# Asking for x's chunks further ahead, and summing them two batches before they are centred

## What was changed

The sum of a chunk moves from ahead of the second batch's low part to behind the first batch's. ACT's preparation and DVE's low part of x move from the second batch to the third. Chunks 1 and 2 of x are queued earlier among the first eight batches, and chunk c + 3 is asked for behind the load that follows the first batch of chunk c.

```diff
     def new_x(n):
         c = n // (2 * PER_CHUNK) + 1
-        return c if n % (2 * PER_CHUNK) == 1 and c < CHUNKS else None
+        return c if n % (2 * PER_CHUNK) == 0 and c < CHUNKS else None
...
             load_x(0)
-            for n in range(4):
+            load_adj(0)
+            load_x(1)
+            for n in range(1, 6):
                 load_adj(n)
-            load_x(1)
-            for n in range(4, RING):
+            load_x(2)
+            for n in range(6, RING):
                 load_adj(n)
...
             for n in range(TOTAL):
-                if new_x(n) and new_x(n) + 1 < CHUNKS:
-                    load_x(new_x(n) + 1)
                 if n + RING < TOTAL:
                     sp.wait_ge(multiplied, n + 1)
                     load_adj(n + RING)
+                if n % (2 * PER_CHUNK) == 0 and n // (2 * PER_CHUNK) + 3 < CHUNKS:
+                    load_x(n // (2 * PER_CHUNK) + 3)
...
             for n in range(TOTAL):      # DVE
+                lower(n)
                 if new_x(n):
                     sum_x(new_x(n))
-                lower(n)
-                if new_x(n):
-                    low_of_x(new_x(n))
+                if n > 1 and new_x(n - 2):
+                    low_of_x(new_x(n - 2))
                 beside(n)
...
             for n in range(TOTAL):      # ACT
                 heighten(n)
-                if new_x(n):
-                    prepare(new_x(n))
+                if n > 1 and new_x(n - 2):
+                    prepare(new_x(n - 2))
                 beside(n)
```

## The program it belongs to

```python
def _L0_gnn_ref(x, adj, h):
    return (1.0 - ALPHA) * (adj @ x) + ALPHA * h
def _L1_gnn_ref(values, adjacency, W, b):
    fc_sc = values @ W + b
    d = jnp.sum(adjacency, axis=1)
    d_inv_sqrt = 1.0 / (jnp.sqrt(d) + OVERFLOW_MARGIN)
    laplacian = adjacency * d_inv_sqrt[:, None] * d_inv_sqrt[None, :]
    return laplacian @ fc_sc
x = _layernorm(x + _L0_gnn_ref(x, adj, L0_gnn_h), axis=-1)
x = _layernorm(x + _L1_gnn_ref(x, adj, L1_gnn_W, L1_gnn_b), axis=-1)
```

## Baseline

| what | value |
|---|---|
| median of 3 runs | 1529.09 us |
| profiled execution | 1528.09 us, span 1526.0 us |
| busy, share of the span | PE 96%, DVE 70%, ACT 59% |
| first matmul starts | 11.81 us |
| ACT copies row pair 0's first sums out | 120.83 us |
| PE busy in stretches from 0 to 140 us | 0 to 10: none; 10 to 30: 14.15 us; 30 to 40: 7.16; 60 to 80: 15.38; 90 to 110: 16.88; the other stretches of ten full |
| PE waits for ACT's high part, 0 to 140 us | 26.4 us in 7 waits, the longest 11.8 us |
| matmul groups with the high part, PE unstalled | start at 50.35, 53.07, 55.79 us |
| DMA in 10 to 25 us | 417, 433, 421 GB/s in stretches of 5 us |
| granted clock of PE | 0.68 in 25 to 30 us, 0.73 in 40 to 50 us, 1.00 in 50 to 90 us |

### Its profile

One profiled execution on the slowest core, in us unless ns is written; L12 is line 12 of the kernel. 1 busy time (PEld: TensorE's weight loads), 2 busy tenths in 40 slices (PEclk: granted clock), 3 DMA queues, 4 the chain that ended last, 5 costly groups with the idle time before them and its releaser, 6 DMA issues.

```text
span 1526.0 us, 16316 instructions
## 1 busy us (share of the span) xinstructions
PE 1460.0 (96%) x6464; PEld 1201.4 (79%) x6464; DVE 1065.8 (70%) x1009; ACT 899.6 (59%) x947; POOL 44.3 (3%) x88
## 2 busy tenths in 40 slices
PE   5989999999999999999999999999999999997875
PEld 4768888888888888888888888888888888886664
DVE  5889977767676666555676766657666756987775
ACT  6787856656555555444565565545555545765655
POOL 0000000000000000000000000000000000000000
PEclk9999999999999999999999999999999999998988
DMA  9999988887887877666798888978887888997871
GB/s 372 351 336 371 373 304 309 320 289 280 296 282 251 283 243 251 228 242 234 238 337 278 325 295 283 332 256 294 304 285 257 303 273 307 389 386 298 313 273 42
DMA packets 65515, 445.80 MB, mean 292 GB/s; under 512 B 7840, under 2 KB 8096, under 8 KB 14240
## 3 DMA queue, kind: packets, MB, share of 16 engines
q1 hardware_dynamic: 59040, 423.78, 77.2%
q0 software_dynamic: 6400, 20.98, 3.6%
HBM read 434.24 MB, written 10.49 MB: 291 GB/s over the span
## 4 chain that ended last, share of the span: by engine, by line
PE 86%; ACT 5%; DVE 5%; issue 2%; DMA 1%; ACTq 0%; SPq 0%; POOLq 0%; POOL 0%; DVEq 0%
PE acc L764 56%; PE acc L773 28%; ACT high L540 3%; DVE low L383 3%; DMA x_raw<-in_x_dram 1%; PE nat L808 1%; ACT normed L608 1%; DVE bn L408 1%; ACT x_raw L527 1%; PE nat L782 0%; PE side L800 0%; DVE acc_sb L465 0%; ACT std L600 0%; DVE x_sum L370 0%; DVE acc L412 0%
## 5 line engine op out<-in xcount | busy, mean ns | idle before, releaser
L383 DVE TENSOR_TENSOR low<-adj_in,high 128x2048 fp32r<-128x2048 f32 x400 | 910.5, 2288 | 363.4 <-ACT high L540 359.8
L540 ACT CAST high<-adj_in 128x2048 fp32r<-128x2048 f32 x400 | 759.6, 1917 | 364.4 <-PE acc L764 279.4
L764 PE MATMUL acc<-high,x_split 128*128 128x512 f32 x2304 | 645.0, 399 | 47.3 <-ACT high L540 47.3
L764 PEld LDWEIGHTS acc<-high,x_split 128*128 128x128 f32 x2304 | 438.1, 192 | 143.8 <-issue 36.4
L764 PE MATMUL acc<-high,y_split 128*128 128x512 f32 x1792 | 501.4, 392 | 1.2 <-ACT high L540 1.2
L764 PEld LDWEIGHTS acc<-high,y_split 128*128 128x128 f32 x1792 | 336.5, 189 | 71.8 <-issue 2.0
L773 PE MATMUL acc<-low,x_split 128*128 128x512 f32 x1152 | 367.5, 394 | 0.0
L773 PE MATMUL acc<-low,y_split 128*128 128x512 f32 x896 | 294.8, 390 | 0.0
L773 PEld LDWEIGHTS acc<-low,x_split 128*128 128x128 f32 x1152 | 220.0, 191 | 47.0
L773 PEld LDWEIGHTS acc<-low,y_split 128*128 128x128 f32 x896 | 168.7, 188 | 35.4
L547 ACT ACTIVATE acc_sb<-acc,by_row 128x512 f32<-128x512 f32 x16 | 11.0, 688 | 56.2 <-PE acc L773 56.2
(11 more groups left out here) (58 smaller groups left out, 311.0 us busy)
## 6 DMA issues: line engine op xcount, KB each, us to landing
adj_in<-in_adj_dram SPq DMA_DIRECT2D x400, 1024.0 KB, 5.5
part_scratch<-normed POOLq DMA_DIRECT2D x19, 256.0 KB, 5.2
x_raw<-in_x_dram SPq DMA_DIRECT2D x8, 512.0 KB, 7.0
h_in<-in_L_gnn_h_dram POOLq DMA_DIRECT2D x16, 256.0 KB, 5.0
part_in<-part_scratch POOLq DMA_DIRECT2D x16, 256.0 KB, 6.2
out_dram<-normed POOLq DMA_DIRECT2D x16, 256.0 KB, 4.8
normed<-part_scratch POOLq DMA_DIRECT2D x8, 256.0 KB, 4.7
part_scratch<-h_in POOLq DMA_DIRECT2D x5, 256.0 KB, 6.6
```

The costliest lines, as they stand in the source:

```text
L383: nc.vector.tensor_tensor(low[:, t, :, :], adj_in[:, t, :, :], high[n % HIGHS][:, :, :].bitcast(F32), ALU.subtract).then_inc(low_ready, 1)
L540: nc.scalar.copy(high[n % HIGHS][:, :, :], adj_in[:, t, :, :]).then_inc(high_ready, 1)
L764: last = nc.tensor.matmul(to, split[:, k * BATCH + s, u, :], high[n % HIGHS][:, s, :], start=begins_here and s == 0 and u == 1, stop=False)
```

## Timing with the edit

Run time went down by 1.1%.

The kernel with the change takes 1511.33 us (median of four runs, 1510.10 to 1513.59) against 1529.07 us: a ratio of 0.9886, with 0.9869 to 0.9903 as the 95% interval, 17.7 us less. The profiled execution took 1513.59 us, the longest of the four.

What follows compares the result with a forecast made beforehand. PE bounds the whole span, ACT and DVE by turns row pair 0, where DVE would become the bound. Saving 13 us over seven chunks, up to 2 more for late transfers, less 2 for DMA, gave 1516 us, range 1510 to 1523.

Steps and rivals of the forecast that it cites:

- DVE becomes the bound at 11.6 us a chunk: Row pair 0: DVE needs 4 x 2.29 + 1.23 + 1.22, about 11.6 us a chunk if it never waits, against 13.46.
- The three high buffers let DVE lie behind ACT, so that x's rounding is done when DVE asks: Row pair 0: three high buffers let DVE lie over a microsecond behind ACT, so it need not wait for x's rounding.
- The sum made two batches ahead, so that ACT's wait for it goes: Row pair 0: ACT's 2.46 us wait per chunk for DVE's sum goes, leaving ACT about 11.0 us a chunk.
- 1.9 us in each of seven chunks: Row pair 0: a chunk falls from 13.46 to 11.6 us, saving 13 us over seven chunks.
- the late first transfers: Start of row pair 0, PE busy only 14.15 us from 10 to 30 us: up to 2 us more saved.
- The ceiling that the forecast set by PE's work: Row pair 0: PE cannot save more than 120.8 less 11.8 less 32 x 2.72, some 20 us.
- The 2 us taken off for DMA: Row pair 0 would ask DMA about 390 GB/s, the next batches 377, against 417 to 433 at best: 2 us lost.
- The counter-case: Earlier x loads push adj back, its ring empties, PE waits in row pair 1; about 1529 us; within 0.2% had 0.07.
- Faster, with 0.90: Whole kernel: faster by over 0.2% with chance 0.90, within 0.2% with 0.07, slower with 0.03.

## Afterwards

### Why the prediction was right, and where its sum was off

The forecast was 1516 us, 13 us less; it came to 1511.33 us, 17.7 us less. The direction and the bound were right.

In row pair 0, the first 32 batches, x is prepared a chunk at a time: VectorE (DVE) sums its rows, ScalarE (ACT) subtracts the means (the centring) and rounds a high part, and DVE makes x's low part. In between, ACT makes the high parts and DVE the low parts of four batches of adj to a chunk, which TensorE (PE) multiplies.

**The main cause.** The kernel is shorter because DVE waits less in row pair 0. Up to the copy of the first sums its waits (total us, times, longest) were these in the kernel before:

```profile
DVE x_split L377 <- ACT x_split L532: 14.2, 8, 3.7
DVE x_sum L370 <- DMA x_raw<-in_x_dram: 9.0, 4, 4.0
DVE low L383 <- ACT high L540: 4.6, 8, 0.6
```

That is 27.8 us; in the kernel after it is 12.1 us (5.5, 4.3 and 2.3), 15.7 us less, of the 17.0 us by which the copy comes sooner. A chunk costs the 11.28 us of DVE's own work (four low parts of adj, a sum of x, a low part of x) plus whatever DVE waits:

| kernel | DVE's waits in a chunk | cycle | first sums copied out | time |
|---|---|---|---|---|
| before | 1.50 for x's rounding + 0.57 for a high part | 13.46 us (13.83 and 15.63 where x came late) | 120.83 us | 1529.07 us |
| x asked for earlier, order as before | 1.50 + 0.57 | 13.46 | 115.60 | 1523.51 |
| that, and x's low part a batch later | 3.30 for a high part | 14.59 | 121.76 | 1530.99 |
| that, and ACT's centring a batch later instead | 1.51 for x's rounding | 12.80 | 109.20 | 1517.77 |
| both moves, x asked for as before | none, or 1.5 to 4.3 for x's transfer | 11.27 to 15.69 | 110.33 | 1517.17 |
| the whole change | none where adj is there | 11.28 (12.60 and 12.77 where adj came late) | 103.82 | 1511.33 |

11.28 us plus the wait gives 14.58 and 12.79 us for the two kernels with one move, within 0.01 us of what they take, and 13.35 of the 13.46 us. Work and waits add up to the cycle for any engine, so the table alone does not single out DVE. A chunk of the kernel with both moves but the old requests for x does (length, then busy time of PE, its weight loads, DVE, ACT and GpSimd; clock, DMA share and GB/s last):

```profile
82.16:93.44 11.28, 9.68 (x43) 7.67 (x42) 11.22 (x7) 10.95 (x15) 0.00 (x0) 1.00 0.99 404
```

DVE is busy throughout, PE is not, and DMA moves less than the 421 GB/s that it moved elsewhere. ACT is close behind with 10.95 us. The time less the moment of the copy is 1406.8 to 1409.2 us in all six rows, a spread no wider than that of one kernel's runs (1510.10 to 1513.59): no loss later on is seen.

Counted from the end of the sum, ACT needs about 3.8 us until x is rounded (75.65 to 79.46 us in the kernel after). With one low part of adj between, 2.2 us, DVE waits 1.5 us for it; with two, 4.4 us, it does not. But the second of these needs its high part ahead of ACT's centring, or DVE waits 3.3 us for that. The full gain takes both moves: with the loads already early, centring later alone saves 5.7 us (1523.51 to 1517.77), low part later alone costs 7.5, both save 12.2; by the moment of the copy it is 6.4, 6.2 and 11.8 us. (These runs lay on two chips, where the kernel before took 1529.8 and 1528.8 us.)

**DVE becomes the bound at 11.6 us a chunk.** Right, and a little high: 11.28 us measured. The forecast took the mean duration of one low part, 2.29 us, four times; back to back they start 2.20 us apart (75.71 and 77.90 us). The saving in a chunk is 2.18 us and not 1.9. The Trainium skill, in "VectorE: DVE Perf Modes", section "The TRN2 errata", gives 2291 ns for an fp32 tensor_tensor add of 2048 elements; the trace agrees with 2285 to 2289 ns for one subtraction of that size, but that is not the price in a row.

**The three high buffers let DVE lie behind ACT, so that x's rounding is done when DVE asks.** The wait did go, but lying behind is not enough. With ACT's centring alone moved, DVE lay so far behind that ACT waited 0.3 us in a chunk for it to free a high buffer, and DVE still waited 1.51 us for x's rounding. What removes the wait is the second batch of DVE's work between the sum and x's low part. No run changed the number of high buffers, so whether that needs three of them stays open.

**The sum made two batches ahead, so that ACT's wait for it goes.** The wait of 2.46 us went, but no sum is made earlier relative to adj: its place on DVE is unchanged, and its users went back by a batch.

**The terms mis-sized.** From the first centring behind chunk 0 (17.95 us) to the last (101.26 us) there were 83.31 us, and are 70.45 us (16.52 to 86.97): 12.9 us saved in six chunks. Ahead of it 1.4 us are saved, and behind it 2.7 us, where the last preparation stands a batch nearer to the end; together that is the 17.0 us.

The forecast took 1.9 us in each of seven chunks, 13 us, added up to 2 us for the late first transfers and took 2 us off for DMA. In these terms, seven chunks at 2.18 us make 15.3 us. The late transfers were worth more than 2 us: not every chunk took 13.46 us before, since DVE waited 2.70, 2.09 and 0.26 us for x behind chunk 0. With x asked for earlier and nothing else changed these 5.0 us of waits are gone, the first sums are copied out 5.2 us sooner, and the kernel takes 6.3 us less. The forecast had read the 9.0 us that DVE waits for x's transfer, 4.0 of them for chunk 0, but gave them no term of their own. With the 2.8 us that the next paragraph finds lost, the three terms make 17.5 us, near the 17.0. The ceiling that the forecast set by PE's work, 120.8 less 11.8 less 32 x 2.72, is 22 us and not some 20.

**The 2 us taken off for DMA.** A cost of about that size is there, but it was taken off a sum that was too small already. The waits up to 103.82 us in the kernel after (total, times, longest):

```profile
DVE x_split L379 <- ACT x_split L534: 5.5, 4, 3.7
DVE x_sum L372 <- DMA x_raw<-in_x_dram: 4.3, 1, 4.3
ACT high L542 <- DMA adj_in<-in_adj_dram: 4.1, 6, 1.1
...
DVE low L385 <- ACT high L542: 2.3, 4, 0.6
```

ACT waits 4.1 us for adj, mostly between 36 and 52 us, and there two chunks take 12.60 and 12.77 us in place of 11.28: 2.8 us lost. With both moves but the old requests for x, ACT did not wait for adj at all, and DVE waited 10.3 us for x behind chunk 0: the earlier requests leave a smaller wait, at another place.

The counter-case, a ring that runs empty and takes the gain back in row pair 1, did not come: there PE has no gap, and DMA moves 352 GB/s at a share of 0.92 from 150 to 200 us. It had taken the share of 1.00 at 377 GB/s for a DMA that can do no more; row pair 0 of the kernel after took 421 GB/s from 30 to 100 us, at a share of 1.02. The forecast had asked about 390 of it, with 4.5 MB for a chunk; four pieces of 1024 KB and one of 512 KB are 4.72 million bytes, which in 11.28 us is 418 GB/s, about what was moved. A still shorter cycle would ask for more than those 421 GB/s, and no run shows what it would get.

The Trainium skill, in "DMA: Bandwidth & Descriptors", section "Specifications", gives about 358 GB/s as a core's limit from HBM, half of a stack's 716 for each of two cores, and 435 GB/s as the fabric's. By the first, estimated, a chunk's 4.72 MB would take 13.2 us; 11.28 us were measured, with one core at work, so the measurement decides for the higher rate here.

**Faster, with 0.90.** Rightly sure: the wait stood in every chunk's rows, and behind row pair 0 PE had no gap from 150 to 200 us, so that what was gained arrived at the end.

### What to carry to other kernels

When two engines hand a small job to and fro between the pieces of a large one, count from the hand-over: the engine that waits needs enough of its own work between giving the job away and wanting it back, and the inputs of that work must be made ahead of the job on the other engine. Moving one side alone can lose (here 7.5 us). A cycle is the busy engine's work at the spacing of its instructions, not at their mean durations, plus its waits; and a quicker cycle asks for its inputs sooner, so loads that were hidden come late unless they move as well (here 1517.2 us with the old requests, 1511.3 with the earlier ones).

### What was not expected of the hardware

PE's granted clock fell in row pair 0 of the kernel before, and in the chunk where it did no time was lost by it. After PE had stood for 2.84 us, ahead of 39.20 us, eight matmuls took 3.78 us where a later eight took 1.98 us. The two stretches are one chunk each (clock, DMA share and GB/s last):

```profile
33.58:47.04 13.46, 10.62 (x35) 8.16 (x34) 11.34 (x7) 11.01 (x14) 0.00 (x0) 0.75 0.83 298
74.33:87.79 13.46, 11.22 (x49) 8.94 (x49) 11.33 (x7) 10.94 (x14) 0.00 (x0) 1.00 0.95 351
```

At a mean clock of 0.75 (between the levels of 1.2 and 2.4 GHz) as at 1.00 the chunk takes 13.46 us, set by DVE's work and its waits for ACT. With the change the clock is 1.00 from 30 to 100 us, with 3.3 us of gaps left on PE; by these two chunks that is a sign of the gain and not a source of it.
